# The first pair of each sequence's gathers is made to wait for copied expert blocks too, all pairs two blocks apart

### What is the reference?

```python
x = x + attn(layernorm(x))            # (16, 512, 128)
xn = layernorm(x).reshape(-1, 128)    # 8192 tokens
weights, selected = sparsemixer(xn @ router_w.T)   # top 2 of 8
out = 0
for e in range(8):
    h = silu(xn @ w_gate[e].T) * (xn @ w_up[e].T)  # 256 wide
    out += dense_w[:, e:e+1] * (h @ w_down[e].T)
return x + out
```

### What was edited?

The loop of the gathers waited for `yb_ok` only from the second pair of a sequence on, for `blocks + 2 * v + 1` copied blocks. Now every pair waits, for `blocks + 2 * v + 3`: 3, 5, 7 and 9 blocks beyond those that the sequence needs, cut at NB = 136. The waits for the stores and for the combined buffers stay. No data and no operation change.

```diff
                 for n in range(U // 2):
                     pool.wait_ge(yb_out[n], blocks // U * 16)
                 wait(pool, comb_ok, (q - 1) * TPS)
                 for v in range(TPS):
-                    if v:
-                        pool.wait_ge(yb_ok, min(blocks + 2 * v + 1, NB))
+                    pool.wait_ge(yb_ok, min(blocks + 2 * v + 3, NB))
                     for j in range(2):
                         nc.gpsimd.indirect_dma_start(
                             ga[:, q % 2 * TPS + v, j, :], None, ys_dram[0:blocks * P, :],
```

### What did one profiled run look like?

The page is one execution under the profiler, slowest core; times in us unless marked ns, Lnnn a source line. Parts: engine busy times, 40 slices in busy tenths (PEclk is TensorE's granted clock), DMA queues, the critical chain, the costliest instruction groups (busy, mean ns, idle before and its releaser), DMA issues.

```text
span 608.0 us, 19983 instructions
## 1 busy us (share of the span) xinstructions
PE 513.9 (85%) x5988; PEld 371.6 (61%) x5988; DVE 437.1 (72%) x1719; ACT 323.0 (53%) x1145; POOL 335.3 (55%) x461
## 2 busy tenths in 40 slices
PE   0598999899999999999894019999999999999970
PEld 0267787677777777777663006666666666666650
DVE  2568999999999999999988803445555555556553
ACT  1446776776776766777554004544554554454430
POOL 1222221876666776667757782055655655555555
PEclk9999999999999999999995558999999999999995
DMA  9412221333232222222211212244555555555543
GB/s 308 175 38 41 46 37 30 73 71 71 62 67 56 72 57 52 46 57 53 56 45 53 83 52 61 84 115 125 140 150 138 141 151 135 139 146 145 139 111 89
DMA packets 120135, 56.45 MB, mean 93 GB/s; under 512 B 53473, under 2 KB 115297, under 8 KB 119777
## 3 DMA queue, kind: packets, MB, share of 16 engines
q1 hardware_dynamic: 109248, 33.32, 22.4%
q0 software_dynamic: 8192, 16.79, 10.0%
q10 hardware_dynamic: 2592, 5.06, 2.2%
HBM read 27.60 MB, written 23.59 MB: 84 GB/s over the span
## 4 chain that ended last, share of the span: by engine, by line
PE 39%; POOL 5%; issue 3%; DMA 2%; DVE 1%; SPq 0%; POOLq 0%; ACT 0%; DVEq 0%
PE chb L605 20%; PE pp L631 5%; PE pv L631 5%; PE chb L615 5%; POOL expert_in L1055 4%; PE pm L623 1%; PE tp L623 1%; POOL ga L1117 1%; PE pv L487 1%; DMA qk<-qk 1%; DMA ga<-expert_out,row_all 0%; DMA xb<-expert_in 0%; DMA expert_in<-xn,slot_r 0%; DVE acc L1032 0%; PE chb L535 0%
## 5 line engine op out<-in xcount | busy, mean ns | idle before, releaser
L1117 POOL DMA_INDIRECT ga<-expert_out,row_all x128 | 122.0, 953 | 112.6 <-DMA expert_out<-yb 38.7
L1055 POOL DMA_INDIRECT expert_in<-xn,slot_r x128 | 127.6, 997 | 77.3 <-DVE slot_r L772 53.2
L1019 DVE TENSOR_TENSOR h<-sil,chb 128x256 f32<-128x256 f32 x136 | 57.2, 421 | 119.0 <-ACT sil L432 119.0
L605 PE MATMUL chb<-wgu,xbT 128*128 x272 | 141.7, 603 | 0.0
L347 ACT ACTIVATE pT<-chb 128x512 f32<-128x512 f32 x128 | 76.6, 598 | 81.4 <-DVE mx L789 43.8
L432 ACT ACTIVATE sil<-chb 128x256 f32<-128x256 f32 x136 | 52.1, 383 | 112.8 <-PE chb L605 112.8
L789 DVE TENSOR_REDUCE mx<-chb 128x8 f32<-128x512 f32 x128 | 85.4, 675 | 3.9 <-PE chb L535 3.5
L615 PEld LDWEIGHTS chb<-ident,h 128*128 128x128 f32 x272 | 38.3, 141 | 72.6 <-issue 39.3
L554 PE MATMUL pp<-wp,xyT 128*128 128x272 f32 x128 | 50.2, 476 | 4.2 <-DVE t L874 2.6
L1077 POOL TENSOR_TENSOR tq<-t,rr 128x128 f32<-128x128 f32 x64 | 26.9, 421 | 48.5 <-issue 44.0
L615 PE MATMUL chb<-ident,h 128*128 128x128 f32 x272 | 52.2, 274 | 0.3 <-DVE h L1019 0.3
(11 more groups left out here) (140 smaller groups left out, 1158.9 us busy)
## 6 DMA issues: line engine op xcount, KB each, us to landing
xb<-expert_in SPq DMA_DIRECT2D x136, 64.0 KB, 2.0
expert_out<-yb SPq DMA_DIRECT2D x68, 128.0 KB, 1.9
xa<-x SPq DMA_DIRECT2D x16, 256.0 KB, 3.6
out<-oo SPq DMA_DIRECT2D x32, 128.0 KB, 2.0
qk<-qk SPq DMA_DIRECT2D x64, 48.0 KB
wgu<-w_gu ACTq DMA_DIRECT2D x1, 2048.0 KB, 9.0
expert_in<-xn,slot_r POOLq DMA_INDIRECT x128
ga<-expert_out,row_all POOLq DMA_INDIRECT x128, 2.8
```

Of the source, the lines that this page charges most:

```text
L605: nc.tensor.matmul(chb[:, b % 2, :], xbT[:, b % 4, :], wgu[:, e, :], start=True, stop=True).then_inc(gu_done, 1)
L1019: nc.vector.tensor_tensor(h[:, b % 4, :], sil[:, b % 2, :], chb[:, b % 2, FF:2 * FF], ALU.mult).then_inc(h_ok, 1)
L1055: nc.gpsimd.indirect_dma_start(xs_dram, bass.IndirectOffsetOnAxis(ap=slot_r[:, q % 4, 2 * v + k:2 * v + k + 1], axis=0), xn2[:, t % 16, :] ...
L1117: nc.gpsimd.indirect_dma_start(ga[:, q % 2 * TPS + v, j, :], None, ys_dram[0:blocks * P, :], bass.IndirectOffsetOnAxis(ap=row_all[:, q * T ...
```

### How long did it take before?

| what | value |
|---|---|
| median of 3 runs | 608.41 us (605.93 to 609.3) |
| the profiled execution's own time | 609.87 us |
| its span | 608.0 us |
| TensorE busy | 513.9 us (85%) |
| VectorE busy | 437.1 us (72%) |
| ScalarE busy | 323.0 us (53%) |
| GpSimd busy | 335.3 us (55%) |
| GpSimd gathers (L1117) | 128, 122.0 us busy, 953 ns each |
| TensorE gate and up (L605) | 272, 141.7 us busy |

### Faster or slower?

The edit hardly moved the run time (+0.41%).

| | before | after |
|---|---|---|
| median of 24 runs each | 607.83 us (605.93 to 610.14) | 610.04 us (608.55 to 614.76) |
| span of the profiled execution | 608.0 us | 608.9 us |
| start of the last copy of a block (L1026) | 589.93 us | 588.34 us |
| start of the last gather | 602.45 us | 603.28 us |
| from the one to the other | 12.52 us | 14.94 us |

The ratio of the times is 1.0041, 95% interval 1.0028 to 1.0054, which is 2.5 us more; the medians lie 2.2 us apart. The spans differ by 0.9 us only, since in the profiled execution after, the last block was copied 1.6 us sooner.

The account below looks back on a forecast made before the run. TensorE was taken to bound the expert part until the last blocks, GpSimd's back-to-back gathers the end. The second pair's 1.2 us and at most 0.1 us from the third gave 608.4 + 1.3 = 609.7 us, range 607.8 to 611.2 us.

Parts of the forecast that it names:

- the expert part itself costs nothing: Expert part until the last blocks: TensorE bounds it, gathers still come early, GpSimd's idle time only moves; no cost expected.
- the end is GpSimd's run of gathers: End of kernel: GpSimd gathers without pause, 13 steps of 1.27 us from 585.88 to 602.45 us, then landing, combine and store.
- the second pair's wait for the 133rd block: Last sequence but one: second pair begins near 587.1 us instead of 585.88, so the last eight gathers and end slip 1.2 us.
- nothing else on this path moves: End path: beyond the second pair's 1.2 us, third pair's wait adds at most 0.1 us, fourth's nothing; nothing is removed.
- the pause: Unexplained 1.94 us idle before the gather at 584.62 us; two more among late gathers add 3.3 us, 613.0 us; slower: 0.10.

### Why was the prediction right on the side and half short in size?

The main cause of the measured outcome: near the end GpSimd issues one gather right behind the other, and the change starts this run of gathers 2.6 us later against the end of the blocks, since the first pair of the last sequence but one now waits for the 131st block's copy. The measured ratio is 1.0041 (1.0028 to 1.0054), 2.5 us; the last gather moved from 12.52 to 14.94 us behind the start of the last block's copy, 2.4 us. With the new waits in the last sequence but one alone the kernel showed the same 14.94 us and a ratio of 1.0038 (1.0020 to 1.0055); with them in every sequence but that one, 12.59 us and 0.9998 (0.9983 to 1.0012).

**That the expert part itself costs nothing: right.** The claim was that TensorE bounds the blocks and that GpSimd's idle time only moves. TensorE's matmuls waited for VectorE once for 0.3 us between 400 and 590 us, before and after. GpSimd's idle time for freed buffers went from 22.2 to 4.7 us there and came back as waits for copies and stores, and the run with the new waits in all sequences but the last one but one found no cost clear of noise.

**That the end is GpSimd's run of gathers: right.** From the second gather of the last sequence but one on, seven gathers of that sequence and eight of the last follow in steps of about 1.26 us, then landing, combine and store. In 0.95 us of each step GpSimd is busy. The Trainium skill, page "DMA: Bandwidth & Descriptors", section "SWDGE vs HWDGE vs iDMA", says that GpSimd's transfers are prepared in software, by a program that computes the descriptor bytes. The traces agree in that each gather keeps the engine itself busy for 0.95 us. What the prediction did not see is a second limit of the same length in the kernel before. The last sequence's gathers also wait until VectorE's 56th combine has freed their buffers. That was over at 592.47 + 0.35 = 592.82 us, and the first of these gathers began 0.77 us later, at 593.59 us, after 0.34 us of idle time in place of 0.30. So an earlier run of gathers would have gained next to nothing there, while a later one shows in the time. In the kernel after, this combine was over at 591.22 us, 3.26 us ahead of the gather at 594.48 us, and no longer counted.

**That the second pair's wait for the 133rd block is worth 1.2 us: right, but it is not the wait that binds.** With the new waits of the second, third and fourth pairs alone, the second pair began 2.84 us ahead of the last copy in place of 4.05, and the last gather came 1.16 us later; the ratio was 1.0023 (1.0003 to 1.0043).

**That nothing else on this path moves: wrong, the step that failed.** The prediction named the first pair's new wait, for the 131st block, but gave it no term and no reason for that; its sum began with the second pair. In the trace before, this block's copy was over at 583.29 + 0.29 = 583.58 us, ahead of the pair's second gather at 584.62 us, so the wait could pass for covered. But that gather followed the end of the wait ahead of its pair at a fixed distance. Before, the first gather began 8.20 us ahead of the last copy, when VectorE had freed its buffers, and the second 2.89 us behind it. After, the 131st copy is over at 581.70 + 0.29 = 581.99 us and the first gather begins at 582.76 us, 5.58 us ahead of the last copy, which is 2.62 us later; the second comes 2.89 us behind it once more, and the second pair, at 586.91 us, finds its 133rd block copied since 585.23 us. So the delay is 2.62 us, and 2.42 us of it arrive at the last gather. With the first pairs' new wait alone the last gather stood at 14.96 us and the ratio was 1.0032 (1.0015 to 1.0049): that is the whole cost within the noise. The two parts, 2.44 and 1.16 us when each stood alone, don't add up, since both act on the same run of gathers and the later release counts.

**What the pause did.** In the two traces 1.94 us of idle time, with no releaser named, lie between the two gathers of this pair, where other pairs have 0.30 us. The prediction named this pause, but only as a danger that might be added between other gathers, not as something that moves with the pair. The second gather begins 3.66 us after the wait ahead of the first is over: the combine that ended it before was over at 580.61 + 0.35 = 580.96 us and the gather began at 584.62 us; after it was 581.99 and 585.65 us. It goes by the wait and not by the first gather. In two kernels the first gather came later after the wait, held up by gathers of the sequence ahead: the one with the second, third and fourth pairs' new waits alone, and the one with the new waits in all sequences but this one. The second gather stayed at 5.31 us ahead of the last copy in both, 3.66 us (579.22 to 582.88) and 3.67 us (576.84 to 580.51) after the combine's end. With a step of 1.26 us in place of 2.89, the first pair would be done 1.63 us sooner, the second pair's wait (start at -2.84 us, as in the run of the later pairs) would bind, and a cost near 1.2 us would have come out, since the kernel before could not have gained from the lack of the pause: its last sequence waited for its buffers until 592.82 us anyway. That is worked out, not shown: eight more gathers ahead of the first sequence did not move the pause in either kernel, so no run is without it.

**The time:** 609.7 us was forecast from 608.4 us, 610.04 us was the median, with 607.83 us before. The forecast difference was 1.3 us and the measured one is 2.5 us by the ratio. That the two times lie only 0.3 us apart is in part luck: the forecast started from a median of 3 runs that was 0.6 us above the one of 24; from 607.83 us the same sum gives 609.1 us.

### What carries over to other kernels?

A wait that only moves idle time in the steady part can still cost in the last rounds: find the stretch at the end where an engine's instructions follow one another without waiting, and follow the change to the first instruction of that stretch. Ask for each instruction there not only what it waits for but what it stands behind: in this kernel the second gather kept its 3.66 us behind the end of the wait ahead of its pair, so the new wait moved it and all behind it by 2.6 us, though this wait ended before the gather's old start. Ask also which second limit ends at the same time as the stretch, since it bounds what a change the other way could gain. When two new waits act on one such run, take the later release and don't add them.

### What did the runs show that was not expected?

Between the two gathers of the first pair of the last sequence but one, GpSimd idled 1.94 or 1.95 us in six of the eight kernels. In the two in which the first gather began only 6.84 us ahead of the last copy, held up by the gathers before it, it idled 0.58 us, and the second gather stood at -5.31 us as in the kernel before. The second gather thus goes by the wait (3.66 or 3.67 us after the end of the combine or copy that ends it) and not by the first gather. Only in the kernel before with eight more gathers it is 3.78 us; there the first gather, too, came 0.89 us after the combine in place of 0.77, and the profile names a store as what it waited for. No other second gather of a pair idled over 0.35 us in the kernels before and after. Its cause was not found; neither the one wait more for each sequence that the change adds to GpSimd's program nor eight more indirect transfers moved it.
